# Second layer of a two-layer graph network: one-hots weighted tile by tile, logits inside the softmax pauses, index columns at static addresses

### What does this kernel compute?

```python
ld = node_feats @ we_dst
ls = node_feats @ we_src
logit = ld[dst] + ls[src] + be
logit = jnp.where(logit >= 0, logit, NEG_SLOPE * logit)
m = jax.ops.segment_max(logit, dst, num_segments=N)
ev = jnp.exp(logit - m[dst])
denom = jax.ops.segment_sum(ev, dst, num_segments=N)
a = ev / denom[dst]
hv = node_feats @ w_proj + b_proj
msg = hv[src] * a[:, None]
c = jax.ops.segment_sum(msg, dst, num_segments=N)
...
```

### What does the change do?

In the second layer the scaling of rows on ScalarE and the one-hots for 13 tiles are gone. For each tile VectorE now makes a weighted one-hot (`EW`): one instruction compares the index with the destinations and multiplies by the weights; TensorE takes the gathered rows themselves. The destination logits of the next group are issued mostly in the pauses of the softmax chain (6 + 2 + 7 + 4 of 26), the rest after every third product. ScalarE squares and compares the destinations of the group after the next at the end of a group's weights. SyncE loads the `ld` rows of a group before its other lists, and each of these waits only for what it overwrites. The columns `endT` (first layer) and `relT` (second) are copied once per pass or group to fixed places, so the per-tile instructions have static addresses. In the first layer ScalarE's one-hot stands ahead of its relu. POOL's gathers wait for the product (`t_mm`) where they waited for the scaled row.

```diff
...
-        EQ = [z([HC, 128]) for _ in range(2)]
+        lrows = [z([SB * 2, 128]) for _ in range(2)]
...
-        Gs = [z([128]) for _ in range(4)]
+        EW = [z([128]) for _ in range(4)]
...
-        lrow = [EQ[p].rearrange("p a b -> p (a b)")[0:1, 0:CH] for p in range(2)]
-        lprod = [EQ[p][:, SB:2 * SB, :] for p in range(2)]
+        lrow = [lrows[p].rearrange("p a b -> p (a b)")[0:1, 0:CH] for p in range(2)]
+        lprod = [lrows[p][:, SB:2 * SB, :] for p in range(2)]
...
+        endS = sb("endS", [128, 2, PASS])
+        relS = sb("relS", [128, 2, SC])
...
             def load_group(i, s):
                 q = i * 2 + s
-                after(sp, dif_ok, q - 1)
-                settle(sp, "sp")
-                after(sp, sq2_a, 2 * (q - 1))
-                settle(sp, "sp")
                 after(sp, lw_tr, q - 1)
                 settle(sp, "sp")
-                sp.dma_start(mts[s][0:SC], meta[1:4, ds(q * (SC * T), SC * T)].rearrange("k (t e) -> t k e", e=T)).then_inc(meta_in[s], 16)
-                sp.dma_start(near[:, s, :], meta[0:1, ds(q * (SC * T), SC * T)].broadcast_to([128, SC * T])).then_inc(near_in[s], 16)
                 for c in range(2):
                     at = bases(mybir.EngineType.SP, q * SC + c * HC, HC)
                     for j in range(HC):
                         sp.dma_start(LW[c * HC + j:c * HC + j + 1, s, :], ld_d[0:1, ds(at[j], 128)]).then_inc(lw_in[s], 16)
+                after(sp, sq2_a, 2 * (q - 1))
+                settle(sp, "sp")
+                sp.dma_start(near[:, s, :], meta[0:1, ds(q * (SC * T), SC * T)].broadcast_to([128, SC * T])).then_inc(near_in[s], 16)
+                after(sp, dif_ok, q - 1)
+                settle(sp, "sp")
+                sp.dma_start(mts[s][0:SC], meta[1:4, ds(q * (SC * T), SC * T)].rearrange("k (t e) -> t k e", e=T)).then_inc(meta_in[s], 16)
             for s in range(2):
                 load_group(0, s)
...
             for q in range(PASSES * 2):
                 for j in range(SC):
                     if j % HC == 0:
-                        after(pool, gs_ok, (q - 2) * SC + j + HC)
+                        after(pool, t_mm, (q - 2) * SC + j + HC)
                         after(pool, z_mm, q - 1)
                     gather(G[:, q % 2 * SC + j, :], x1_tab[:, :], q * SC + j).then_inc(rows_landed[q % 2], 16)
...
                 after(act, o_mm, k - 1)
                 nc.scalar.copy(STs[ring(g)], bank[4 + g % 2][:, :]).then_inc(st_ok, 1)
-            groups(act, [(0, distance), (1, relu), (0, one_hot), (4, evac)])
+            groups(act, [(0, distance), (0, one_hot), (1, relu), (4, evac)])
             act.wait_ge(acc_ok, TILES)
...
                 act.wait_ge(z_mm, q + 1)
                 after(act, lg_ok, q)
                 nc.scalar.mul(low[0:SC, :], bank[4 + s][0:SC, 0:T], SLOPE).then_inc(low_ok, 1)
-
-                if more:
-                    near_square(q + 1, 1 - s, 0)
-                    near_hot(q + 1, 1 - s, 0)
-                    spread_windows(q + 1, 1 - s)
                 act.wait_ge(dif_ok, q + 1)
                 after(act, ev_tr, q)
                 nc.scalar.activation(exd[0:SC, :], dif[0:SC, :], ACT.Exp).then_inc(exp_ok, 1)
                 act.wait_ge(ev_tr, q + 1)
                 after(act, sum_ok, (q - 1) * SC)
-                after(act, gs_ok, (q - 1) * SC)
+                after(act, ew_ok, (q - 1) * SC)
                 nc.scalar.copy(evr[:, s], bank[7][:, 0:2 * SC].rearrange("p (a t) -> p a t", a=2)).then_inc(ev_ok, 1)
-            def scale_rows(q, s, j):
-                t = q * SC + j
-                u = (s * SC + j) % 4
-                if j == 0:
-                    act.wait_ge(ev_ok, q + 1)
-                after(act, t_mm, t - 3)
-                nc.scalar.activation(Gs[u], G[:, s * SC + j, 1:F + 1], ACT.Copy, scale=evr[:, s, 0, j:j + 1]).then_inc(gs_ok, 1)
+                if more:
+                    spread_windows(q + 2, s)
+                    for c in range(2):
+                        near_square(q + 2, s, c)
+                        near_hot(q + 2, s, c)
             def second(i, last=False):
                 for s in range(2):
-                    q = i * 2 + s
-                    more = not (last and s == 1)
-                    weights(q, s, more)
-                    for j in range(SC):
-                        scale_rows(q, s, j)
-                        if more and j == SC // 5:
-                            near_square(q + 1, 1 - s, 1)
-                        if more and j == 2 * (SC // 5):
-                            near_hot(q + 1, 1 - s, 1)
+                    weights(i * 2 + s, s, not last)
             act.wait_ge(cleared, 3)
-            spread_windows(0, 0)
-            for c in range(2):
-                near_square(0, 0, c)
-                near_hot(0, 0, c)
+            for q in range(2):
+                spread_windows(q, q)
+                for c in range(2):
+                    near_square(q, q, c)
+                    near_hot(q, q, c)
             second(0)
             with act.Fori(1, PASSES - 1) as i:
                 second(i)
...
             def softmax_mm(i, s, more):
                 q = i * 2 + s
+                ahead = iter(range(SC))
+
+                def dst_logits(n):
+                    if more:
+                        for _ in range(n):
+                            dst_logit(q + 1, 1 - s, next(ahead))
                 pe.wait_ge(rows_landed[s], (i + 1) * (16 * SC))
                 nc.tensor.matmul(bank[4 + s][0:SC, 0:T], G[:, s * SC:(s + 1) * SC, F + 1], ident[:, :], start=False, stop=True).then_inc(z_mm, 1)
+                dst_logits(6)
                 pe.wait_ge(sc_ok, 3 * q + 1)
                 after(pe, run_ok, 2 * q)
                 settle(pe, "pe")
                 nc.tensor.matmul(bank[6][0:1, 0:SC], fw[0:SC, T - 1:T], ident[0:SC, 0:SC], start=True, stop=True).then_inc(last_tr, 1)
+                dst_logits(2)
                 pe.wait_ge(run_ok, 2 * q + 2)
                 after(pe, cr, 3 * q)
                 settle(pe, "pe")
                 nc.tensor.matmul(bank[6][0:SC, 64:65], run[0:1, s, 0:SC], ones[0:1, 0:1], start=True, stop=True).then_inc(run_tr, 1)
-                if more:
-                    tr_windows(q + 1, 1 - s)
+                dst_logits(7)
                 pe.wait_ge(exp_ok, q + 1)
                 after(pe, ev_ok, q)
+                after(pe, lw_ok, q + 1)
                 settle(pe, "pe")
                 nc.tensor.transpose(bank[7][:, 0:SC], exd[0:SC, 0:T], ident[0:SC, 0:SC])
                 nc.tensor.matmul(bank[7][:, SC:2 * SC], exd[0:SC, T:T + 1].broadcast_to([SC, 128]), ident[0:SC, 0:SC],
                                  start=True, stop=True).then_inc(ev_tr, 1)
+                dst_logits(4)
+                return ahead
             def sums(q, s, j):
                 t = q * SC + j
                 u = (s * SC + j) % 4
-                pe.wait_ge(gs_ok, t + 1)
-                if j % HC == 0:
-                    pe.wait_ge(eq_ok, 2 * q + j // HC + 1)
+                pe.wait_ge(ew_ok, t + 1)
                 after(pe, sum_ok, t - 3)
-                nc.tensor.matmul(bank[u][:, 0:128], Gs[u], EQ[j // HC][:, j % HC, :], start=True, stop=True).then_inc(t_mm, 1)
+                nc.tensor.matmul(bank[u][:, 0:128], G[:, s * SC + j, 1:F + 1], EW[u], start=True, stop=True).then_inc(t_mm, 1)
             def second(i, last=False):
                 for s in range(2):
                     q = i * 2 + s
                     more = not (last and s == 1)
-                    softmax_mm(i, s, more)
-                    if more:
-                        for j in range(3):
-                            dst_logit(q + 1, 1 - s, j)
+                    rest = softmax_mm(i, s, more)
                     for j in range(SC):
                         sums(q, s, j)
-                        if more and j >= 3:
-                            dst_logit(q + 1, 1 - s, j)
-
-            tr_windows(0, 0)
+                        if j == 0 and not last:
+                            pe.wait_ge(ev_ok, q + 1)
+                            tr_windows(q + 2, s)
+                        if more and j % 3 == 2:
+                            for k in rest:
+                                dst_logit(q + 1, 1 - s, k)
+                                break
+
+            for q in range(2):
+                tr_windows(q, q)
             for j in range(SC):
                 dst_logit(0, 0, j)
             second(0)
...
             def ends(k, g, i):
                 after(dve, o_mm, k - 1)
+                if g == 0:
+                    after(dve, eoh_ok, k * GT)
+                    v.tensor_copy(endS[:, 0, :], endT[:, ds(i * PASS, PASS)]).then_inc(ends_in, 1)
+                    dve.wait_ge(ends_in, i + 1)
                 for j in range(GT):
-                    v.tensor_scalar(EOH[ring(g)][:, j, :], iota_w, endT[:, ds(k * GT + j, 1)], None, ALU.is_equal).then_inc(eoh_ok, 1)
+                    c = g * GT + j
```

(29 more changed lines are left out.)

### What did one profiled run look like?

One profiled execution on the slowest core, in us unless ns is written; L12 is line 12 of the kernel. 1 busy time (PEld: TensorE's weight loads), 2 busy tenths in 40 slices (PEclk: granted clock), 3 DMA queues, 4 the chain that ended last, 5 costly groups with the idle time before them and its releaser, 6 DMA issues.

```text
span 4525.5 us, 96396 instructions
## 1 busy us (share of the span) xinstructions
PE 3432.2 (76%) x19691; PEld 2458.9 (54%) x19691; DVE 2321.8 (51%) x6315; ACT 2125.1 (47%) x3882; POOL 3246.0 (72%) x3273
## 2 busy tenths in 40 slices
PE   4698888888888888888476787766676766767676
PEld 3577777777777777776243444433344433434342
DVE  2466665566656655566544444444434444444436
ACT  2455544444445444444444454444445444544434
POOL 3777777777777777775577777777777777777740
PEclk9899999999999999999768668678867787677757
DMA  5655555555555555553222332232223222322210
GB/s 125 182 174 167 152 165 150 164 155 161 154 151 167 153 161 148 167 146 99 79 75 75 76 81 75 74 80 74 74 75 81 74 74 75 82 74 75 74 38 29
DMA packets 409332, 503.92 MB, mean 111 GB/s; under 512 B 101159, under 2 KB 330081, under 8 KB 409118
## 3 DMA queue, kind: packets, MB, share of 16 engines
q1 hardware_dynamic: 301598, 284.83, 20.1%
q0 software_dynamic: 104832, 216.49, 19.9%
q10 hardware_dynamic: 2690, 0.73, 0.1%
HBM read 486.41 MB, written 15.26 MB: 111 GB/s over the span
## 4 chain that ended last, share of the span: by engine, by line
POOL 46%; PE 23%; issue 19%; DVE 5%; DMA 5%; DVEq 2%; ACT 1%; SPq 1%; ACTq 0%; POOLq 0%
POOL G L456 46%; PE bank L844 4%; PE bank L809 3%; PE bank L743 3%; PE bank L765 3%; PE bank L744 3%; PE bank L750 3%; DMA G<-q_tab,srcT 2%; PE bank L756 1%; DVE accT L980 1%; DVE Z L970 1%; DMA G<-x_tab,srcT 1%; DVE Z L963 1%; DVEq L196 0%; DVEq L241 0%
## 5 line engine op out<-in xcount | busy, mean ns | idle before, releaser
L456 POOL DMA_INDIRECT G<-x_tab,srcT x1612 | 1658.8, 1029 | 496.2 <-issue 486.4
L456 POOL DMA_INDIRECT G<-q_tab,srcT x1612 | 1535.1, 952 | 510.2 <-issue 481.4
L1094 DVE SCALAR_TENSOR_TENSOR Z<-Z,evr,bank 128x128 f32 x1612 | 560.7, 348 | 768.5 <-PE bank L844 616.9
L844 PE MATMUL bank<-Z 128*128 128x128 f32 x3224 | 877.9, 374 | 48.8 <-DVE Z L1094 47.7
L631 ACT ACTIVATE Z<-G,evr 128x128 f32<-128x128 f32 x1612 | 597.5, 396 | 445.2 <-PE bank L844 420.6
L980 DVE TENSOR_TENSOR accT<-accT,bank 128x128 f32 x1612 | 451.0, 280 | 690.3 <-PE bank L765 469.5
L844 PEld LDWEIGHTS bank<-Z 128*128 128x128 f32 x3224 | 575.4, 231 | 405.8 <-issue 271.6
L743 PE MATMUL bank<-ident,G 128*128 128x128 f32 x3224 | 649.1, 284 | 150.8 <-DMA G<-q_tab,srcT 104.4
L809 PE MATMUL bank<-Z 128*26 128x128 f32 x3224 | 728.1, 323 | 3.7 <-ACT Z L601 3.7
L744 PE MATMUL bank<-Z 128*128 128x128 f32 x3224 | 642.9, 282 | 0.0
L743 PEld LDWEIGHTS bank<-ident,G 128*128 128x128 f32 x3224 | 507.6, 199 | 163.8 <-issue 163.3
(11 more groups left out here) (153 smaller groups left out, 2386.4 us busy)
## 6 DMA issues: line engine op xcount, KB each, us to landing
Z<-p_tab SPq DMA_DIRECT2D x1612, 64.0 KB
Z<-meta SPq DMA_DIRECT2D x62, 896.0 KB
Z<-meta SPq DMA_DIRECT2D x62, 832.0 KB
Z<-meta SPq DMA_DIRECT2D x62, 768.0 KB
G<-q_tab,srcT POOLq DMA_INDIRECT x1612
G<-x_tab,srcT POOLq DMA_INDIRECT x1612
Z<-ld_d SPq DMA_DIRECT2D x1612, 0.5 KB
x_tab<-X SPq DMA_DIRECT2D x13, 264.0 KB, 2.1
```

The costliest lines, as they stand in the source:

```text
L456: return pool.indirect_dma_start(to, None, of, bass.IndirectOffsetOnAxis(ap=srcT[:, t:t + 1], axis=0))
L844: nc.tensor.matmul(bank[u][:, 0:128], Gs[u], EQ[j // HC][:, j % HC, :], start=True, stop=True).then_inc(t_mm, 1)
L1094: v.scalar_tensor_tensor(out=win, in0=win, scalar=evr[:, s, 1, j:j + 1], in1=bank[(s * SC + j) % 4][:, 0:128], op0=ALU.mult, op1=ALU.add). ...
```

### How fast was the old version?

| what | value |
|---|---|
| median of 3 runs | 4518.83 us (4517.11 to 4520.62) |
| the profiled execution | 4527.36 us, its span 4525.5 us |
| TensorE (PE) busy | 3432.2 us, 76% |
| POOL busy | 3246.0 us, 72% |
| VectorE (DVE) busy | 2321.8 us, 51% |
| ScalarE (ACT) busy | 2125.1 us, 47% |
| gathers of the first layer, first and last start | 90.6 to 2116.1 us |
| gathers of the second layer, first and last start | 2210.0 to 4359.2 us |
| granted TensorE clock, 100 to 2190 us | 0.93 |
| granted TensorE clock, 2300 to 4400 us | 0.74 |

### What was predicted before the run?

The prediction took POOL's gathers to bound the second layer (and POOL the first): 4519 - 124 (shorter gathers) + 3 (last group) + 8 (new waits) = 4406 us, range 4385 to 4460.

### What happened to the run time?

Faster: a run takes 2.7% less time than it did.

The changed kernel took 4395.83 us (median of 8 runs, 4394.34 to 4396.78) against 4516.33 us (8 runs, 4509.65 to 4520.62) of the kernel before: ratio 0.9734, interval 0.9724 to 0.9745, so 120.5 us less. The prediction was 4406 us.

The account below looks back on a forecast made before the run.

Parts of the forecast that it names:

- POOL bounds the second layer, and its gathers are lengthened by the compares: Second layer: POOL sets the time; without the broadcast compares its 1612 gathers fall from 1029 to 952 ns, saving 124 us.
- The new form of one-hot leaves gathers alone: Second layer: the first layer's one-hot form, with a multiply, would not lengthen gathers; the 124 us gain was conditional on this.
- saves nothing directly: Second layer: removing ScalarE's row scaling and moving logits into softmax pauses gains no time directly, since POOL doesn't wait for them.
- TensorE's low clock as the way to slower: Second layer: PE stays at its low level, 35.5 us a group, 50 us more, 4569 us; chance of slower 0.04.
- The two corrections: Second layer, time given back: last group some 3 us later through per-tile one-hots, plus 8 us allowed for new waits.

### Why was the prediction right, and where it missed?

The main cause of the 120.5 us: VectorE's broadcast compares, two of 1.9 us in each of 62 groups, held POOL's gathers in the layer where POOL issues gathers back to back. Without them the 1612 gathers take 1533.2 us in place of 1658.8, and POOL's idle time stays at 496.2 us.

**POOL bounds the second layer, and its gathers are lengthened by the compares (predicted 124 us, measured 125.6): right.** From the timelines of the kernel before, the 207 gathers that overlap a compare take 132.5 us more than 207 times the median of 947 ns; all others together some 1 us more. Put back as dead work in the changed kernel, the compares bring gathers of 1032 ns and 4522.7 us. Dead instructions of 1945 ns with one tensor operand leave them at 947 ns and the time at 4385.2 us. The compares read two tensors from SBUF; the others one. The dead instructions are also another operation (TENSOR_SCALAR in place of TENSOR_TENSOR), but the kernel before has TENSOR_TENSOR both ways: 332 gathers start within one of the first layer's additions `accT<-accT,bank` (280 ns), whose second tensor lies in PSUM, and none takes more than 0.95 us; of 12 that start within the softmax's maximum of two SBUF tensors (L1070, 254 ns), 11 end 0.82 to 0.83 us after it and take up to 1.03 us. So it is the second tensor in SBUF, and not the operation. The Trainium skill's page "SBUF — State Buffer", section "Who interferes with whom", says that a VectorE instruction with two SBUF inputs contends with a GpSimd instruction that reads SBUF, since its second input comes through a read interface that both share. The trace agrees, as the gather reads its indices (`srcT`) from SBUF: of the 126 gathers that start within a compare of the kernel before, 120 end 0.81 to 0.84 us after it, whatever remained of the compare, and the 6 others start in its first 0.04 us. Of the 81 that had started before the compare, 78 took no more than 1 us, so what is held lies at the start of a gather.

**The new form of one-hot leaves gathers alone: right, but for a small remainder.** 951 ns, the same as in the first layer. With the index at unit step instead of two it is 948 ns, and the one-hot takes 365 ns at either step. In the changed kernel 87 of the 414 gathers that start within a one-hot do take 0.98 to 1.05 us and end 0.81 to 0.83 us after it, some 5 us in all.

**Moving the logits and removing the row scaling "saves nothing directly": the step that missed.** I read from TensorE's 311 us of waiting for rows that its side had slack, and took the slack for something that would remain. It was slack against gathers of 1.33 us each, gap included. With the compares replaced by tile-wise one-hots in the old kernel and nothing else changed, the gathers shrink to 949 ns, TensorE's wait for rows falls to 3.6 us (from 2300 to 4500 us), POOL waits 332.6 us for the consumers, and the time is 4703 us, slower than before. With every part of the change but the logits' new order, so that they stand between the products again, it is 4852 us, and POOL waits 498.8 us for the products. So the new order saves nothing of POOL's time, as I said, but without it the freed gathers give a loss. It is a condition of the gain, and that the forecast held without it is luck: the change brought both.

**TensorE's low clock as the way to slower (35.5 us a group, 4569 us): the right mechanism, but it did not come in the changed kernel, and where it came it cost more.** In the two slower kernels just named TensorE worked without a gap for 26 to 33 us at a time at the 1.2 GHz level, alternating one product and one logit matmul at 1.28 us a tile, and the clock did not rise. A group there took 38.6 us (4302.70 to 4341.34) with the one-hots alone, and 42.7 and 40.0 us with the whole change but the order, against POOL's 26 x 1.25 = 32.5 us (the prediction has 32.6). With the logits bunched, in the pauses or in one block behind the products (4432.2 us), the clock stood at 0.50 after a pause and came back to 1.00 within each group. Windows of the changed kernel, in two of its groups (length, busy us of PE, PEld, DVE, ACT and POOL, granted clock, DMA share, GB/s):

```profile
4038.00:4043.00 5.00, 4.73 (x24) 3.12 (x25) 1.64 (x7) 0.27 (x1) 3.78 (x4) 0.50 0.24 54
4044.00:4048.00 4.00, 3.52 (x26) 2.51 (x23) 0.98 (x4) 1.27 (x4) 3.08 (x4) 1.00 0.26 56
4049.00:4056.00 7.00, 5.99 (x22) 4.47 (x22) 5.63 (x21) 3.49 (x3) 5.16 (x7) 0.56 0.24 52
4078.00:4088.00 10.00, 9.40 (x55) 6.28 (x53) 7.73 (x29) 5.46 (x5) 7.56 (x9) 1.00 0.24 53
```

The low level lasts for a part of a group, and TensorE catches up at the high one. Taken by windows of one microsecond, 11 of 61 groups of the kernel before passed without a clock of 0.9 or more, and these took 37.6 to 38.3 us; with the one-hots alone it was 26 of 61, with the whole change but the order 53 of 61, and in the changed kernel and the one with the block none. So alternation alone does not keep the clock low, since the kernel before alternates too and reached 2.4 GHz in 50 of its 61 groups. What keeps it low when the gathers are faster is not settled: no run took apart the operands' sizes, the order and the pace of the rows.

**The two corrections, 3 us for the last group and 8 us of new waits: both missed, and both made the forecast too high.** POOL's idle time did not grow (496.2 us in both kernels), and TensorE had no group left that was wholly at the low level. From the last gather's start to the end, the profiled execution took 166.3 us before (4525.5 - 4359.2) and takes 161.0 us now (4393.1 - 4232.1). The last group itself, from the second record of the matmul that completes its logits to the store behind its last sum, got about 1.5 us longer (25.4 to 26.9 us), which VectorE's added one-hots (365 ns each, not the 0.3 us counted on) may explain; but that matmul now comes 3.4 us after the last gather's start, where it came 10.9 us after it, because TensorE no longer lags behind the gathers there. These 5 us are from one execution each: the profiled spans differ by 132.4 us, the medians by 120.5, so the medians do not show them.

### What carries over to other kernels?

When software-issued gathers set the pace, compare the length of one gather stage with another and look for the engine instruction that overlaps the long ones; here VectorE instructions with two SBUF tensors held them, and those with the second tensor in PSUM, or with a per-partition scalar in its place, hardly or not at all. Before counting a gain on the bounding engine, ask what the next engine does at its low clock: its slack against the old pace is not slack against the new one. The order of small and large matmuls can decide at which clock TensorE runs, so test the order together with the gain that depends on it.

### What was unexpected about the hardware?

TensorE stayed at the 1.2 GHz level through 33 us of unbroken work (32.98 us busy of 33.00) while product and logit matmuls alternated, and reached 2.4 GHz in each group where they were bunched; yet in the kernel before, with the same alternation, it reached 2.4 GHz in 50 of 61 groups. Between one product and one logit in turn and two blocks of 26, with the rest of the kernel the same, lay 420 us (4852.2 against 4432.2 us). And an instruction's second tensor operand in SBUF, 13 values broadcast to 1664, was enough to hold another engine's gather until the instruction's end and 0.82 us beyond, though only a gather that starts within it.
